# Spreading the maxima blocks of an attention stage over its score pairs, and reordering the preparation of the next image

**Profile.** How to read it: one execution, slowest core, us unless ns; L and a number is a source line. 1 busy time by engine, 2 the same in 40 slices (tenths; PEclk the granted TensorE clock), 3 DMA queues, 4 the chain that set the end, 5 groups by cost and what they waited for, 6 DMA issues and landing times.

```text
span 11959.3 us, 162896 instructions
## 1 busy us (share of the span) xinstructions
PE 10764.0 (90%) x35816; PEld 3829.4 (32%) x35816; DVE 9623.1 (80%) x12688; ACT 7762.5 (65%) x12782; POOL 8094.2 (68%) x6558
## 2 busy tenths in 40 slices
PE   4988989898988989999999999999999999999998
PEld 1222222222222223333333333333333333333333
DVE  4554545454554449999999999999999999999999
ACT  2333333333433348888888888888888888888888
POOL 7140412304040019999999999999999999999999
PEclk9999999998999999999999999999999999999999
DMA  2010110101010014444444444444444444444444
GB/s 59 3 31 10 24 30 4 30 3 30 10 24 2 3 59 176 176 176 182 184 177 176 177 184 183 176 176 178 185 182 176 176 180 184 181 176 176 181 184 180
DMA packets 408768, 1435.35 MB, mean 120 GB/s; under 512 B 180386, under 2 KB 180514, under 8 KB 268198
## 3 DMA queue, kind: packets, MB, share of 16 engines
q1 hardware_dynamic: 408486, 1431.85, 32.2%
HBM read 1380.04 MB, written 51.62 MB: 120 GB/s over the span
## 4 chain that ended last, share of the span: by engine, by line
DVE 23%; issue 23%; PE 8%; ACT 4%; POOL 3%; DVEq 2%; POOLq 0%; ACTq 0%; DMA 0%; SPq 0%
DVE bbank L1054 11%; DVE h L1075 10%; POOL e L951 3%; PE vbank L1258 2%; PE vbank L1257 2%; PE ybank L1309 2%; DVE qn L1044 2%; ACT L1132 1%; ACT sz L1129 1%; PE ubank L1261 1%; PE bbank L1299 1%; ACT da L1199 1%; ACT so L1167 1%; DVE dl L1033 1%; DVE yb L1040 1%
## 5 line engine op out<-in xcount | busy, mean ns | idle before, releaser
L985 POOL TENSOR_TENSOR pr<-h,cc 128x512 f32<-128x512 f32 x4109 | 5156.4, 1271 | 542.7 <-DVE h L1075 542.6
L1075 DVE TENSOR_TENSOR_SCAN h<-da,h,bbank 128x512 f32<-128x512 f32 x3596 | 4498.3, 1262 | 0.0
L1309 PE MATMUL ybank<-pr,m_small 128*128 128x512 f32 x8212 | 4141.6, 595 | 0.3 <-POOL pr L985 0.3
L550 ACT ACTIVATE prob<-st 128x512 f32<-128x512 f32 x2048 | 1111.3, 595 | 2208.6 <-PE st L687 2203.7
L1199 ACT ACTIVATE da<-dl,a 128x512 f32<-128x512 f32 x3599 | 2445.6, 713 | 148.5 <-DVE dl L1033 138.5
L1054 DVE TENSOR_TENSOR bbank<-bbank,du 128x512 f32<-128x512 f32 x3597 | 2416.9, 672 | 4.2 <-POOL du L955 2.1
L339 DVE TENSOR_REDUCE mpart<-s 128x1 f32<-128x512 f32 x2048 | 1347.7, 685 | 1324.4 <-PE s L598 1288.6
L1299 PE MATMUL bbank<-bcs,selb 96*128 96x512 bf16 x3598 | 1387.4, 386 | 474.3 <-DVE h L1075 464.6
L282 POOL TENSOR_TENSOR qm<-qf,qh 128x512 bf16<-128x512 f32 x56 | 64.7, 1156 | 2556.2 <-ACT qh L529 2555.8
L1309 PEld LDWEIGHTS ybank<-pr,m_small 128*128 128x128 f32 x8212 | 1519.4, 191 | 829.6 <-POOL pr L985 377.4
L707 PE MATMUL ob<-prob,vv 128*64 128x512 f32 x4096 | 1107.0, 619 | 25.9 <-ACT prob L550 13.9
(11 more groups left out here) (159 smaller groups left out, 12840.5 us busy)
## 6 DMA issues: line engine op xcount, KB each, us to landing
cc<-c_rows SPq DMA_DIRECT2D x1032, 1024.0 KB, 8.3
cc<-c_rows SPq DMA_DIRECT2D x258, 512.0 KB, 11.5
upw<-up SPq DMA_DIRECT2D x260, 256.0 KB, 10.3
xin<-x SPq DMA_DIRECT2D x128, 512.0 KB, 6.7
out<-ot SPq DMA_DIRECT2D x256, 128.0 KB, 2.3
zw<-zn_tokens SPq DMA_DIRECT2D x780, 32.0 KB, 10.6
c_rows<-crows SPq DMA_DIRECT2D x258, 36.0 KB
zn_tokens<-znb SPq DMA_DIRECT2D x64, 128.0 KB, 2.0
```

The source lines that it names most:

```text
L550: act.activation(prob[t % 4][:, :], st[t % 4][:, :], ACT.Exp).then_inc(exp_done, 1)
L985: pool.tensor_tensor(pr[:, n % 8, :], h[:, n, :], cc[par][:, n, :], ALU.mult).then_inc(prod_done, 1)
L1075: dve.tensor_tensor_scan(h[:, n, :], decay, inp, h[:, n, TB - 1:TB], ALU.mult, ALU.add).then_inc(scan_done, 1)
L1309: pe.matmul(ybank[:, :], w("ident"), pr[:, n % 8, :], start=False, stop=(n == S - 1))\
```

**Timings so far.**

- time, median of 3 runs: 11967.96 us (11967.04 to 11969.87)
- profiled execution: 11961.15 us, its span 11959.3 us
- slices 1 to 15 of 40 (some 299 us each): TensorE / VectorE / ScalarE busy, typical: 8 to 9 / 4 to 5 / 3 tenths
- slices 17 to 40: TensorE / VectorE / ScalarE / GpSimd busy: 9 / 9 / 8 / 9 tenths
- attention, 440 to 4400 us: TensorE, VectorE, ScalarE busy: 3549.55, 1939.95, 1410.91 us of 3960 us
- granted TensorE clock in that stretch: 0.96 of full speed

**Task.**

```python
x = x.reshape(B, Cc, H // 2, 2, W // 2, 2).mean(axis=(3, 5))
gap = x.mean(axis=(2, 3), keepdims=True)
tg = tok(gap * x)
q = tg @ Wq.T + bq
k = tg @ Wk.T + bk
xK = jax.nn.sigmoid(q) * k + tg
...
xQ = tok(ph)            # two depthwise branches with gelu, then 1x1 convolutions
xV = tok(x) @ Wo.T + bo
attn = jax.nn.softmax(jnp.einsum('bqc,bkc->bqk', xQ, xK) * Cc ** (-0.5), axis=-1)
prompt = jnp.einsum('bqk,bkc->bqc', attn, xV)
z = prompt @ Wp.T + bp + xV
mu = z.mean(-1, keepdims=True)
var = z.var(-1, keepdims=True)
zn = (z - mu) / jnp.sqrt(var + EPS) * gn + bn_
```

**Patch.** A pair now gets one block (in every third pair two) behind its scores and one behind its value matmuls, over 14 pairs in place of 11. The value matmuls of a chunk's last pair move behind the first scores of the next chunk, and with them the copy of `ob` and the projection. The blocks run through the keys outermost, so that one reduction ends the maxima, and the maxima rows go to bank `s1[0]` in place of `mb`. The normalisation on VectorE is cut into steps that stand between the blocks. The deferred chunk takes 12 blocks; the preparation takes the other 20, issues its key and gate matmuls two chunks ahead and its values one ahead, and the eighth chunk waits for the rounded keys of the next image one by one. The first image's own blocks begin inside its preparation. The core of the diff:

```diff
@@ -28,12 +28,13 @@
 TB = 512
 NQ = N // TB
 KT = N // P
-S1_PER_PAIR = 3
+S1_BLOCKS = (1, 1, 2, 1, 1, 2, 1, 1, 2, 1, 1, 2, 1, 1, 0, 0)
+S1_AFTER = 14
+S1_EARLY = 12
 S1_FIRST = 8
-ROWS_AT = 12
-ROW_T = 28
-RSTD_T = 20
-ZT_BLOCK = 8
+ROWS_AT = 14
+ROW_T = 30
+RSTD_T = 14
...
             def maximum(g, t):
 
+                kc, qb = t // 4, t % 4
                 dve.wait_ge(s1_mm, g * 32 + t + 1)
-                dve.tensor_reduce(mpart[:, t:t + 1], s1[t % 2][:, :], AX.X, ALU.max).then_inc(s1_max, 1)
-                if t % 8 == 7:
-                    qb = t // 8
-                    dve.wait_ge(s1_max, g * 32 + t + 1)
-                    if t == 7:
-                        dve.wait_ge(mrow_mm, g)
-                    dve.tensor_reduce(mq[:, qb:qb + 1], mpart[:, t - 7:t + 1], AX.X,
+                dve.tensor_reduce(mpart[:, qb * 8 + kc:qb * 8 + kc + 1], s1[t % 2][:, :], AX.X,
+                                  ALU.max).then_inc(s1_max, 1)
+                if t == 31:
+                    dve.wait_ge(s1_max, g * 32 + 32)
+                    dve.wait_ge(mrow_mm, g)
+                    dve.tensor_reduce(mq[:, :], mpart[:, :].rearrange("p (q k) -> p q k", k=8), AX.X,
                                       ALU.max).then_inc(mq_done, 1)
 
...
@@ -432,27 +456,28 @@
                 before = not (first and j == 0)
                 pb, pp, pj = (b, p, j - 1) if j > 0 else (b - 1, 1 - p, NQ - 1)
                 deferred = more and j == NQ - 2
-                if deferred or (not more and j == NQ - 1):
-                    quotients(pb, pp, pj)
-                    if deferred:
-                        for ch in TAPS_AT.get(j, ()):
-                            for k in range(5):
-                                tap(b + 1, ch, k)
-                    normalise(pb, pj)
-                    if deferred:
-                        keys_values(b + 1, 1 - p, g + 1)
-                        shift_row(g + 1, (j + 1) % 2)
-                    return
+                last = not more and j == NQ - 1
+                blocks = 0 if last else S1_EARLY if deferred else 32
                 todo = [(ch, k) for ch in TAPS_AT.get(j, ()) for k in range(5)] if more else []
                 for t in range(32):
-                    maximum(g + 1, t)
-                    if t == ZT_BLOCK and before:
+                    if t < blocks:
+                        maximum(g + 1, t)
+                    if t == 5 and before:
                         quotients(pb, pp, pj)
-                    if t > ZT_BLOCK and t % 2 == 0 and todo:
+                    if t == 7 and before:
+                        moments(g - 1)
+                    if t == 9 and before:
+                        variances(g - 1)
+                    if t == 19 and before:
+                        centred(g - 1)
+                    if t == 21 and before:
+                        normalised(pb, pj)
+                    if t > 9 and t % 2 == 0 and todo:
                         tap(b + 1, *todo.pop(0))
-                if before:
-                    normalise(pb, pj)
-                shift_row(g + 1, (j + 1) % 2)
+                if deferred:
+                    keys_values(b + 1, 1 - p, g + 1)
+                if not last:
+                    shift_row(g + 1, (j + 1) % 2)
                 if more and j == 1:
                     mean(b + 1)
 
...
 
                 g = b * NQ + j
                 deferred = more and j == NQ - 2
+                fresh = more and j == NQ - 1
+                begun = first and j == 0
                 if more and j == 2:
                     act.wait_ge(gap_v, (b + 1) * 3 + 3)
                 for t in range(KT):
-                    if t == RSTD_T and not (first and j == 0):
+                    if t == 2 and fresh:
+                        round_keys(b + 1, 1 - p, NQ - 1)
+                    if t == 2 and not fresh and not begun:
+                        outputs(g - 1)
+                    if t == RSTD_T and not begun:
                         rstds(g - 1)
                     if t == ROW_T and not deferred and (more or j < NQ - 1):
                         shift(g + 1, (j + 1) % 2)
@@ -545,11 +579,11 @@
                         n = (8, 12, 16, 22).index(t)
                         scaled(1 - p, 2 * (j - 2) + n // 2, n % 2)
                     act.wait_ge(st_mm, g * KT + t + 1)
-                    if t >= 4:
+                    if t >= 4 or not (fresh or begun):
                         act.wait_ge(pv_mm, g * (KT // 2) + (t - 4) // 2 + 1)
                     act.activation(prob[t % 4][:, :], st[t % 4][:, :], ACT.Exp).then_inc(exp_done, 1)
-                outputs(g)
                 if deferred:
+                    outputs(g)
                     keys_queries(b + 1, 1 - p)
                     shift(g + 1, (j + 1) % 2)
 
...
@@ -616,25 +667,21 @@
 
             def keys_queries(b, p, behind, pq):
 
-                if behind is not None:
-                    for t in range(S1_FIRST):
-                        score_block(behind, pq, NQ - 1, t)
-                for ch in range(NQ):
+                def gates(ch):
                     g = b * NQ + ch
                     cols = slice(ch * TB, ch * TB + TB)
                     pe.wait_ge(tg_ready, g * 2 + 2)
                     pe.wait_ge(kb_done, g - 1 if ch > 0 else g)
-                    if ch < 2 and behind is not None:
+                    if ch == 0 and behind is not None:
                         pe.wait_ge(exp_done, behind * KT)
                     pe.sem_inc(pe_passed, 1)
                     for half in range(2):
                         lo = 64 * half
                         pe.matmul(st[2 * (ch % 2) + half][:, :], w("wqk")[lo:lo + 64, :], kt[p][lo:lo + 64, cols],
                                   start=True, stop=True).then_inc(qk_mm, 1)
-                    if behind is not None:
-                        for t in range(S1_FIRST + 3 * ch, S1_FIRST + 3 * ch + 3):
-                            score_block(behind, pq, NQ - 1, t)
-                    pe.wait_ge(v_done, g)
+
+                def own_values(ch):
+                    pe.wait_ge(v_done, b * NQ + ch)
                     if ch == 0 and behind is not None:
                         pe.wait_ge(z_step, (behind - 1) * 9)
                     pe.sem_inc(pe_passed, 1)
@@ -644,6 +691,8 @@
                                        start=True, stop=True)
                     mm.then_inc(v_mm, 1)
 
+                def own_queries(ch):
+                    g = b * NQ + ch
                     pe.wait_ge(gelu_done, g + 1)
                     if ch == 0:
                         if behind is not None:
@@ -652,61 +701,90 @@
                         pe.wait_ge(qf_done, g)
                     pe.matmul(ob[:, :], wc[:, :], yc[:, ch * TB:ch * TB + TB], start=True,
                               stop=True).then_inc(ph_mm, 1)
+
                 if behind is not None:
-                    pe.wait_ge(v_done, b * NQ + NQ)
-                    max_rows(behind)
+                    weighted(behind - 1, pq, KT - 2)
+                gates(0)
+                gates(1)
+                if behind is not None:
+                    for t in range(S1_EARLY, S1_EARLY + S1_FIRST // 2):
+                        score_block(behind, pq, NQ - 1, t)
+                own_values(0)
+                if behind is not None:
+                    for t in range(S1_EARLY + S1_FIRST // 2, S1_EARLY + S1_FIRST):
+                        score_block(behind, pq, NQ - 1, t)
+                t = S1_EARLY + S1_FIRST
+                for ch in range(NQ):
+                    own_queries(ch)
+                    if behind is not None and t < 32:
+                        score_block(behind, pq, NQ - 1, t)
+                    if ch < NQ - 1:
+                        own_values(ch + 1)
+                    if behind is not None and t < 32:
+                        score_block(behind, pq, NQ - 1, t + 1)
+                        t += 2
+                    if behind is not None and ch == NQ - 2:
+                        max_rows(behind)
+                    if ch < NQ - 2:
+                        gates(ch + 2)
+                    if behind is None and ch >= 2:
+                        for own in range(4 * (ch - 2), 4 * (ch - 1)):
+                            rounded(0, own)
+                            score_block(0, 0, 0, own)
 
             def chunk(b, p, j, first, more):
 
                 g = b * NQ + j
                 par = j % 2
+                begun = first and j == 0
                 deferred = more and j == NQ - 2
                 fresh = more and j == NQ - 1
-                ahead = not deferred and (more or j < NQ - 1)
-                blocks = 0
+                pb, pp = (b, p) if j > 0 else (b - 1, 1 - p)
+                blocks, total = 0, S1_EARLY if deferred else 32 if more or j < NQ - 1 else 0
+
+                def ahead(blocks):
+                    if fresh:
+                        rounded(b + 1, blocks)
```

(168 more changed lines are left out.)

**Effect.** Faster: a run takes 4.2% less time than it did.

The changed kernel took 11456.01 us (median of 4, 11454.99 to 11457.5) against 11967.5 us before: ratio 0.9575, 95% interval 0.9558 to 0.9591, so 511 us less. The profiled execution spans 11453.8 us.

A forecast was written before the change was run, and what follows sets the result against it. TensorE's stream was taken to pace ordinary chunks, a chain of handovers the preparations. Gains of 200, 60, 320 and perhaps 50 us summed to about 630 us, giving 11340 us, between 11210 and 11500.

The forecast's parts named there:

- Ordinary chunks: Attention's ordinary chunks: 11 three-block pairs lose 5.5 us per chunk; spreading blocks gains 4 us net, about 200 us in all.
- Chunk ends, 60 us on top: Chunk ends, and the eighth chunk with its successor: about 1 us gained per chunk, 60 us.
- First image's preparation, 50 us: Preparation of the first image: a gain of perhaps 50 us.
- Preparations between images, 320 us: Seven preparations: gates two steps ahead and fewer blocks bring steps to 5 us, 46 us each, 320 us.
- the 10.47 us step: One of eight preparation steps, read as gates, three blocks, values and queries following in order; estimated 5 us after the change.
- the row of waits that the prediction began with: TensorE's waits in the attention for a bank VectorE has not reduced: 561 times, 313 us, put inside three-block pairs.
- The way to be slower: VectorE's in-order work delays reductions 0.5 us in 28 gaps per chunk, preparation stays chain-bound: near 12250 us; slower: 0.03.
- the three estimated terms: Chunk ends 60 us, first image's preparation perhaps 50 us, preparations between images 320 us.
- the one term worked out pair by pair from rows: Ordinary chunks: some 0.5 us lost per three-block pair, 4 us net per chunk, about 200 us.

**Why the prediction was right, and where its reasons were not.**

The kernel was forecast at 11340 us between 11210 and 11500 us and took 11456 us. The main cause is one kind of wait, taken away in two places: TensorE stood still ahead of a maxima block (two bfloat16 matmuls towards the next chunk's row maxima) because VectorE had not yet reduced the block two before it in the same PSUM bank. The changed kernel took 212 us more with three blocks behind the scores of a pair again, and 85.5 us more with a third block in six of the eight steps of a preparation and its gate matmuls issued one step ahead in place of two.

- **Ordinary chunks: right, in mechanism and size.** It was said that the third block of a pair loses some 0.5 us, that spreading the blocks removes this, and that more changes between bfloat16 and float32 matmuls take a part back, 4 us net per chunk. Measured: 57.53 to 53.74 us, 3.79 us net; a pair with three blocks fell from 4.12 to 3.70 us. With three blocks put back behind the scores of a pair and all else left as changed, a chunk took 57.21 us and the kernel 11668.16 us, 212 us more.
- **Chunk ends, 60 us on top: mis-sized.** The 56 intervals outside the preparations gave 196.8 us in all, not 200 and 60. The moved last value pair with all that is left of the change gives 0.32 us per ordinary chunk (57.53 less 57.21), not 1 us, and over the 56 intervals nothing: with three blocks put back they took 3224.6 us, against 3219.1 us before the change.
- **First image's preparation, 50 us: mis-sized.** It gave 12.4 us. No row stood behind the estimate. In the kernel before most of its steps already took 3 to 4 us, since no blocks were mixed into them; now, with blocks in them, they take up to 5.3 us.
- **Preparations between images, 320 us: right in size (300.3 us measured), wrong in its reasons, so the size is in part luck.** The step that failed is the reading of the 10.47 us step as a chain of handovers that the look-ahead of the gate matmuls breaks up. With the gates one step ahead in place of two the kernel took 11458.35 us and its steps 4.17 us, as after. The third block in a step counts for more: it waited mostly 2.1 to 3.2 us for the maximum of the step's first, and VectorE reached that only behind the step's key operations. The sign of it stood in the row of waits that the prediction began with: of its 313 us some 134 us were these waits, and the prediction gave all of it to the ordinary pairs. Two errors in the sum also offset each other: it took every step at 10.47 us before and 5 us after, and the means were 9.45 and 4.11 us. With a third block put back the kernel took 11541.51 us with the gates one step ahead and 11463.7 us with them two ahead. So the look-ahead is worth 78 us beside a third block, and without one 2.3 us.
- **TensorE's clock: not seen at all.** Behind those waits the granted clock fell from 1.00 to 0.50, and the same matmuls took up to 2.07 us in place of 1.1 us. The Trainium skill, "TensorE: Matmul & The Clock Gate", section "Part 1: The HAM clock gate", gives a general rule: "the default state is throttled, and activity releases the throttle." This trace agrees: 0.50 behind a wait of 3.20 us, 1.00 in all seven preparations once the waits are gone. With two idle matmuls per step put into the kernel before to fill the wait, it took 11873.09 us, 99 us less, some 14 us of which belong to two other standstills that were absent there. The clock stayed at 1.00 only in the first preparation of that run, where a deferred chunk (the seventh of an image) with its preparation took 106.3 us, against 85.7 us after the change. An estimate from that: of the 300 us about 7 x (106.3 - 85.7) = 144 us belong to the order of the work, and 900.3 - 7 x 106.3 = 156 us to the clock, the 14 us within that. The runs themselves show less: the seven took 900.3 us before, 807.4 us with the idle matmuls, 694.4 us in the changed kernel with a third block put back and the gates one step ahead, and 600.0 us as changed. The 113 us in the middle no run takes apart.
- **The way to be slower** that was named, taps and normalisation steps on VectorE holding back the scattered reductions, did not come: TensorE's matmuls waited 12.5 us in all for maxima.

The sum failed by some 60, 38 and 20 us in the three estimated terms, all on the same side; the one term worked out pair by pair from rows held.

In short: some 195 us came from blocks spread so that none waits for its bank in an ordinary chunk, and putting three blocks back took all of it away. Some 300 us came from the preparations; there the same wait and the lower clock behind it are shown to cost 94 us together in the changed kernel, and the division of the 300 us into some 145 us for the order of the work and some 140 us for the clock is an estimate. The values issued one step ahead, the 12 blocks that went into the deferred chunk and the keys that the eighth chunk awaits one by one were not tried by themselves. Why TensorE stood still for 6 us near the end of two deferred chunks of the kernel before stays open. Two packets of instructions, of 16 and 8 KB, arrived within each of the two standstills, while input loads moved some 200 GB/s for most of it; whether TensorE waited for them was not tried.

**What to carry to other kernels.**

Where two engines alternate over two buffers, put other work of the producer between two uses of the same buffer, and count what the consumer has to do in its own order before it frees one. When identical matmuls have two durations in a trace, read the granted clock of that stretch first: a short wait can cost more behind itself than in itself, and a few idle matmuls inside it are a cheap test of that. Before crediting a reordering, ask whether the engine is already busy without it; here one of two cures was enough.

**What the runs showed of the hardware that was not expected.**

The clock fell behind short waits. Behind one of 3.20 us it went from 1.00 to 0.50 in the kernel before, and with a third block put back into the steps of the changed kernel it was at 0.50 in the sixth preparation (3012 to 3016 us), though no wait ahead of that in the same preparation was above 2.0 us. Waits of 2.10 us in steps of 6.87 us left it at 1.00 for 25 us in the first preparation before, so the same code had two speeds in one execution. Why the first preparation kept the full clock so long, no run shows.

VectorE's addition of two SBUF operands and GpSimd's subtraction of two slowed each other where they met. The timelines of the two engines in the kernel before, one meeting in which VectorE began and one in which GpSimd did:

```profile
651.23 0.69 DVE L418 TENSOR_TENSOR kt<-kb,kt 128x512 f32<-128x512 f32 x1
...
1691.19 1.30 DVE L418 TENSOR_TENSOR kt<-kb,kt 128x512 f32<-128x512 f32 x1
```

```profile
651.33 1.61 POOL L285 TENSOR_TENSOR ka<-kt,ka 64x512 bf16<-64x512 f32 x1
...
1690.80 1.15 POOL L285 TENSOR_TENSOR ka<-kt,ka 64x512 bf16<-64x512 f32 x1 [0.34 <-ACT ka L507]
```

Whichever began second took longer: 1.61 us against 1.15 us on GpSimd, 1.30 us against 0.69 us on VectorE. Both pairs ended within 0.2 us of the time at which one operation after the other would have. No run tested this by itself.
